# Attention and three 2D convolutions over 64 channels: the last channel's convolutions interleaved, an early split moved

**Trace summary.** How to read it: one execution, slowest core, us unless ns; L and a number is a source line. 1 busy time by engine, 2 the same in 40 slices (tenths; PEclk the granted TensorE clock), 3 DMA queues, 4 the chain that set the end, 5 groups by cost and what they waited for, 6 DMA issues and landing times.

```text
span 1410.0 us, 48049 instructions
## 1 busy us (share of the span) xinstructions
PE 1371.8 (97%) x12545; PEld 1250.3 (89%) x12545; DVE 1205.8 (86%) x4324; ACT 1167.8 (83%) x3710; POOL 1126.1 (80%) x1916
## 2 busy tenths in 40 slices
PE   5979999999999999999999999999999999999998
PEld 2538999999999999999999999999999999999987
DVE  4416999999999999999999999999999999999993
ACT  2547888888888888888888888888888888888882
POOL 0116888888889888988888888888898888888982
PEclk8998999999999999999999999999999999999999
DMA  9986888888888989889888888888888888888873
GB/s 341 407 341 137 173 186 183 186 176 181 185 182 180 186 179 195 171 189 183 190 174 188 178 188 178 187 182 185 176 187 182 183 185 183 183 186 181 182 154 61
DMA packets 184760, 269.86 MB, mean 191 GB/s; under 512 B 23585, under 2 KB 123809, under 8 KB 180641
## 3 DMA queue, kind: packets, MB, share of 16 engines
q1 hardware_dynamic: 184304, 268.98, 85.3%
q10 hardware_dynamic: 432, 0.59, 0.1%
HBM read 119.99 MB, written 17.37 MB: 97 GB/s over the span
## 4 chain that ended last, share of the span: by engine, by line
PE 84%; DMA 5%; SPq 3%; DVE 3%; issue 2%; POOL 2%; ACT 1%; POOLq 0%; DVEq 0%; ACTq 0%
PE C_bank L225 17%; PE T_bank L474 14%; PE C_bank L230 11%; PE S_bank L450 9%; PE A_bank L489 8%; PE C_bank L246 6%; PE A_bank L462 6%; PE A_bank L501 5%; PE A_bank L246 5%; SPq L264 3%; DMA pair_sb<-in_pairT 2%; DMA TP<-filters_dram 2%; PE T_bank L398 1%; DMA XT<-in_xT 1%; POOL PR L1297 1%
## 5 line engine op out<-in xcount | busy, mean ns | idle before, releaser
L1297 POOL TENSOR_SCALAR PR<-PR,inv_sum 128x256 f32<-128x256 f32 x1024 | 510.6, 518 | 89.2 <-DVE inv_sum L1049 52.8
L752 ACT ACTIVATE PR<-PR,neg_max 128x256 f32<-128x256 f32 x1024 | 511.4, 505 | 19.7 <-DVE neg_max L1031 16.4
L1031 DVE CUSTOM_DVE_ANT_0 PR<-S_bank,PB 128x256 f32<-128x256 f32 x1024 | 381.9, 417 | 83.2 <-PE S_bank L423 40.1
L474 PE MATMUL T_bank<-ident_sb,PR 128*128 128x128 f32 x2048 | 275.1, 276 | 5.3 <-POOL PR L1297 3.0
L225 PE MATMUL C_bank<-TXS,XS 128*128 128x256 f32 x1134 | 256.6, 315 | 4.7 <-ACT XS L792 2.3
L225 PE MATMUL C_bank<-TYS,US 128*128 128x256 f32 x1134 | 249.8, 310 | 0.1
L474 PEld LDWEIGHTS T_bank<-ident_sb,PR 128*128 128x128 f32 x2048 | 230.4, 141 | 12.7 <-POOL PR L1297 10.9
L766 ACT COPY PT<-T_bank 128x512 f32<-128x512 f32 x384 | 213.8, 590 | 31.5 <-PE T_bank L474 31.4
L752 ACT ACTIVATION_READ_ACCUMULATOR PR<-PR,neg_max 128x1 f32 x1024 | 197.7, 193 | 0.0
L450 PE MATMUL S_bank<-STACK 128*128 128x256 f32 x1008 | 190.2, 300 | 0.3 <-DMA STACK<-QKS 0.2
L225 PEld LDWEIGHTS C_bank<-TXS,XS 128*128 128x128 f32 x1134 | 172.9, 190 | 6.5 <-issue 5.3
(11 more groups left out here) (90 smaller groups left out, 2740.9 us busy)
## 6 DMA issues: line engine op xcount, KB each, us to landing
STACK<-QKS SPq DMA_DIRECT2D x1008, 128.0 KB, 2.4
TP<-filters_dram SPq DMA_DIRECT2D x192, 256.0 KB, 5.0
pair_sb<-in_pairT SPq DMA_DIRECT2D x32, 1024.0 KB, 8.8
XT<-in_xT SPq DMA_DIRECT2D x64, 256.0 KB, 5.4
XR<-in_x SPq DMA_DIRECT2D x64, 256.0 KB, 4.7
out<-OUT SPq DMA_DIRECT2D x64, 256.0 KB, 4.9
W<-in_w SPq DMA_DIRECT2D x4, 256.0 KB, 9.8
filters_dram<-taps ACTq DMA_DIRECT2D x3, 192.0 KB, 9.9
```

The lines of the kernel that those rows point to most:

```text
L474: last = nc.tensor.transpose(T_bank[h % 2][:, j * L + b * P:j * L + (b + 1) * P], PR[:, h, b, j * P:(j + 1) * P], ident_sb[:, :])
L752: nc.scalar.activation(PR[:, h, b, :], PR[:, h, b, :], ACT.Exp, bias=neg_max[:, h, b:b + 1], scale=-1.0, accum_out=row_sum[:, h, b:b + 1]) ...
L1031: nc.vector.tensor_tensor_reduce(out=PR[:, h, b, :], in0=S_bank[h % 2][:, b * L:(b + 1) * L], in1=PB[:, h, b, :], scale=-1.0, scalar=3.0e3 ...
L1297: nc.gpsimd.tensor_scalar(PR[:, h, b, :], PR[:, h, b, :], inv_sum[:, h, b:b + 1], 1.0, ALU.mult, ALU.mult).then_inc(norm_done, 1)
```

**Timings so far.**

| what | value |
|---|---|
| time, median of 3 (lowest, highest) | 1405.02 us (1403.04 to 1407.68) |
| profiled execution, its span | 1411.76 us, 1410.0 us |
| TensorE (PE) busy | 1371.8 us, 97% of the span |
| VectorE (DVE), ScalarE (ACT), GpSimd (POOL) busy | 86%, 83%, 80% |
| mean granted TensorE clock | 0.991 of full speed |

**Computes.**

```python
scores = einsum('bnihd,bnjhd->bnhij', q, k) / sqrt(Hd) + pb[:, None]   # 8 heads of 32
attn = softmax(scores); attn_out = einsum('bnhij,bnjhd->bnihd', attn, v) @ Wo + bo
x = layer_norm(msa + attn_out) * gamma + beta
...
k_f = rfft2(k, s=(512, 512)) / 512; u_f = rfft2(x, s=(512, 512))       # three layers
y = irfft2(u_f * k_f, s=(512, 512))[..., :256, :256]
x = y + x * bias[:, None, None]
```

**Modification.** Three things. The last channel's convolutions use their own tiles (space of the pair bias PB, loaded after the last maximum) and the banks S_bank0 and S_bank1, with their own semaphores, and every engine has a written-out order for the last steps, in which these products stand between those of the channel before; the dummy products are gone. The load of the last channel's x is issued ahead of these tiles. At the head, GpSimd splits channel 2's x^T after channel 0's normalisations.

```diff
+        TP_last = [PB[:, layer, :, :] for layer in range(LAYERS)]
+        X_last, U_last, OUT_last = (PB[:, LAYERS + u, :, :] for u in range(3))
...
+                if is_last(n - 3):
+                    next_x(n - 3)
+                if starts(n - 4, 1) and not is_last(n - 4):
                     next_toeplitz(n - 4, 1)
+                if is_last(n - 3):
+                    sp.wait_ge(max_done, 16 * N)
+                    for layer in range(LAYERS):
+                        sp.dma_start(TP_last[layer], toeplitz_windows(N - 1, layer)).then_inc(last_toep_loaded[layer], 16)
...
-            def keep_busy(products, columns=D):
-
-                for _ in range(products):
-                    nc.tensor.matmul(S_bank[0][:, 0:columns], WS[:, 0, 0, 0, 0:P], WS[:, 1, 0, 0, 0:columns],
-                                     start=True, stop=True)
+            def last_conv(layer, side):
+
+                if side == 0:
+                    pe.wait_ge(max_done, 16 * N)
+                    pe.wait_ge(last_toep_loaded[layer], 16)
+                    if layer == 0:
+                        pe.wait_ge(x1_ready, 2 * N)
+                    else:
+                        pe.wait_ge(x_last, layer)
+                else:
+                    pe.wait_ge(u_last, layer + 1)
+                image = U_last if side else X_last if layer else X1
+                plain_product(S_bank[side], image[:, 0, :], image[:, 1, :], TP_last[layer][:, side, :], c_last)
...
-                if isinstance(m, int) and 6 * m + 2 * layer >= 6 * (N - 2) + 4:
-                    pe.wait_ge(max_done, 16 * N)
-                    if m == N - 2:
-                        keep_busy(8, P)
-                    else:
-                        keep_busy(0 if layer + side == 0 else 5 if side else 7)
...
-            over_channels(pe, first_steps, step, 0, 3)
+            def last_steps():
...
+                conv(N - 3, 2, 0)
+                attend(N - 1)
+                conv(N - 3, 2, 1)
+                conv(N - 2, 0, 0)
+                project_out(N - 1)
+                conv(N - 2, 0, 1)
+                last_conv(0, 0)
+                conv(N - 2, 1, 0)
+                last_conv(0, 1)
+                conv(N - 2, 1, 1)
+                last_conv(1, 0)
+                last_conv(1, 1)
+                conv(N - 2, 2, 0)
+                last_conv(2, 0)
+                conv(N - 2, 2, 1)
+                last_conv(2, 1)
+
+            over_channels(pe, first_steps, step, last_steps, 0, 3)
...
+            def last_copy_u(layer):
+
+                act.wait_ge(c_last, 2 * layer + 1)
+                nc.scalar.copy(U_last.rearrange("p k l -> p (k l)"), S_bank[0][:, :]).then_inc(u_last, 1)
...
+            def last_image(layer):
+
+                dve.wait_ge(c_last, 2 * layer + 2)
+                nc.vector.scalar_tensor_tensor((OUT_last if layer == LAYERS - 1 else X_last).rearrange("p b d -> p (b d)"),
+                                               (X_last if layer else X1[:, :, :]).rearrange("p b d -> p (b d)"),
+                                               cbias_sb[:, layer, N - 1:N], S_bank[1][:, :],
+                                               ALU.mult, ALU.add).then_inc(x_last, 1)
...
-            for n in range(3):
+            for n in range(2):
                 split_xt_high(n)
                 split_xt_low(n)
-                if n == 1:
-                    for h in range(H):
-                        normalise(0, h, (0,))
+            for h in range(H):
+                normalise(0, h, (0,))
...
                 normalise(0, 7)
+                split_xt_high(2)
+                split_xt_low(2)
                 bias_x(0)
                 normalise(1, 0)
...
+            def last_steps():
...
+                normalise(N - 1, 7)
+                toeplitz_x_low(N - 3, 2)
+                deviation(N - 2)
+                toeplitz_x_low(N - 2, 0)
+                toeplitz_high(N - 3, 2)
+                toeplitz_low(N - 3, 2)
+                toeplitz_high(N - 2, 0)
+                toeplitz_high(N - 2, 1)
+                toeplitz_low(N - 2, 1)
+                bias_x(N - 1)
+                toeplitz_low(N - 2, 0)
+                deviation(N - 1)
+                toeplitz_high(N - 2, 2)
+                toeplitz_x_low(N - 2, 1)
+                toeplitz_low(N - 2, 2)
+                toeplitz_x_low(N - 2, 2)
```

More of the change, by code:

```diff
@@ L107, in build @@
         U = sb("U", [P, L])
-        U_last = sb("U_last", [P, B, L])
         US = sb("US", [P, 2, L], f32r)
@@ L144, in build @@
         out_stored = sem("out_stored")
+        last_toep_loaded = [sem(f"last_toep_loaded{l}") for l in range(LAYERS)]
+        c_last, u_last, x_last = sem("c_last"), sem("u_last"), sem("x_last")
         q_done, q_ready = sem("q_done"), sem("q_ready")
@@ L190, in is_first, with over_channels @@
             return isinstance(channel, int) and channel == 0
-        def over_channels(eng, first_steps, step, ahead, behind):
+        def over_channels(eng, first_steps, step, last_steps, ahead, behind):
             first_steps()
@@ L197, in over_channels @@
                 step(n)
-            for n in range(N - ahead, N + behind):
-                step(n)
+            last_steps()
         def wait(eng, s, value):
@@ L265, in stack, with toeplitz_windows @@
                               QKS[32 * c:32 * c + 32, parts, :, :].bitcast(fp32)).then_inc(stack_loaded[c], 16)
+        def toeplitz_windows(n, layer):
+            return bass.AP(tensor=filters_dram.tensor, offset=filters_dram.offset + n * PAD + layer * P * PAD,
+                          ap=[[1, P], [HALF * PAD, 2], [1, L]])
         def load_toeplitz(eng, n, layer):
-            src = bass.AP(tensor=filters_dram.tensor, offset=filters_dram.offset + n * PAD + layer * P * PAD,
-                          ap=[[1, P], [HALF * PAD, 2], [1, L]])
-            eng.dma_start(TP[:, layer, :, :], src).then_inc(toep_loaded[layer], 16)
+            eng.dma_start(TP[:, layer, :, :], toeplitz_windows(n, layer)).then_inc(toep_loaded[layer], 16)
         block = ctx.enter_context(nc.Block())
@@ L343, in store @@
                     return
-                sp.wait_ge(x_ready, 3 * m + 3)
+                if is_last(m):
+                    sp.wait_ge(x_last, LAYERS)
+                else:
+                    sp.wait_ge(x_ready, 3 * m + 3)
                 sp.dma_start(out[bass.ds(m, 1), :, :].rearrange("a (b p) d -> p (a b) d", p=P),
-                             OUT[:, :, :]).then_inc(out_stored, 16)
+                             (OUT_last if is_last(m) else OUT)[:, :, :]).then_inc(out_stored, 16)
             def step(n):
-                if starts(n - 4, 1):
+                if starts(n - 4, 1) and not is_last(n - 4):
                     next_toeplitz(n - 4, 0)
@@ L358, in step @@
                     next_stack(n - 2, 2)
-                if starts(n - 4, 1):
+                if is_last(n - 3):
+                    next_x(n - 3)
+                if starts(n - 4, 1) and not is_last(n - 4):
                     next_toeplitz(n - 4, 1)
+                if is_last(n - 3):
+                    sp.wait_ge(max_done, 16 * N)
+                    for layer in range(LAYERS):
+                        sp.dma_start(TP_last[layer], toeplitz_windows(N - 1, layer)).then_inc(last_toep_loaded[layer], 16)
                 if starts(n - 2, 2):
                     next_stack(n - 2, 3)
-                if starts(n - 3, 1):
+                if starts(n - 3, 1) and not is_last(n - 3):
                     next_x(n - 3)
-                if starts(n - 4, 1):
+                if starts(n - 4, 1) and not is_last(n - 4):
                     next_toeplitz(n - 4, 2)
@@ L371, in first_steps @@
                     step(n)
-            over_channels(sp, first_steps, step, -1, 5)
+            def last_steps():
+                for n in range(N + 1, N + 5):
+                    step(n)
+            over_channels(sp, first_steps, step, last_steps, -1, 5)
             sp.wait_ge(out_stored, 16 * N)
@@ L544, in conv @@
                         pe.wait_ge(qks_step, min(last_q, 4 * N) if isinstance(m, int) else last_q)
[L545 to L548, removed]
                     pe.wait_ge(xs_high, 3 * m + (layer + 1))
@@ L556, in conv @@
                         wait(pe, x_ready, 3 * m)
-                    if is_last(m):
-                        plain_product(C_bank[1], U_last[:, 0, :], U_last[:, 1, :], TP[:, layer, 1, :], c_done)
-                        return
                     pe.wait_ge(tys_step[layer], 2 * m + 2)
@@ L689, in step @@
                 conv(n - 3, 2, 1)
-            over_channels(pe, first_steps, step, 0, 3)
+            def last_steps():
+                conv(N - 3, 0, 0)
+                scores(N - 1, 2)
+                scores(N - 1, 3)
+                attend(N - 2)
+                scores(N - 1, 4)
+                conv(N - 3, 0, 1)
+                transposes(N - 1, 0)
+                scores(N - 1, 5)
+                scores(N - 1, 6)
```

(123 more changed lines are left out.)

**Effect.** Run time stayed within half a per cent, down by 0.37%.

| | before | changed | ratio, 95% interval |
|---|---|---|---|
| time, median of 12 runs (lowest, highest) | 1407.27 us (1403.04 to 1411.25) | 1402.04 us (1399.51 to 1410.60) | 0.9963 [0.9951, 0.9976] |
| changed kernel, compared once more | 1408.5 us (9 runs) | 1399.55 us (5 runs) | 0.9946 [0.9928, 0.9963] |

By the ratios, the change makes the kernel faster by 5.2 us in the first comparison (3.4 to 6.9 us by the interval) and by 7.6 us in the second. The forecast was 8.5 us less than 1405.0 us. The direction holds, the gain was forecast too large, and 1402.04 lies just above the range's 1402.0. The kernel before had a median of 1405.02 us in the three runs that the forecast started from and 1407.27 us in twelve.

A forecast was written before the change was run, and what follows sets the result against it. TensorE was taken as the limit in the middle (97% of the span busy), with gains only at head and tail, where it waits: 1405.0 - 2.5 - 2 - 4 = 1396.5 us, range 1391.5 to 1402.

The forecast's parts named there:

- The wait at the head: Head: with GpSimd's channel 2 splits behind the normalisations, TensorE's 2.78 us wait nearly goes, gaining 2.5 us.
- gaps in GpSimd's work: Head: GpSimd has gaps enough for the 1.9 us of splits before channel 2's projection needs them.
- The clock at the head: Head: if the shorter gap keeps TensorE's clock up for part of some 13 us at 0.50, 2 us more.
- The tail: Last channel: interleaving starts projection about 2 us and convolutions about 4 us earlier and fills waits; 4 us gain.
- The strongest argument against the change: Last two channels: late splits cost 3 us per layer, clock halves without dummies; 1412 us; chance of slower 0.05.
- The starting point: Whole kernel: the time before the change, 1405.0 us, from which the forecast gains were subtracted.

**Why the prediction was too large.**

The main cause of the gain is that TensorE, the limit of the kernel, waits less at the head and runs no dummy products at the tail. At the head, moving GpSimd's splits of channel 2's x^T behind channel 0's normalisations took away 2.78 us of idle time, and the stretch from the first scores of channel 0's second half to channel 2's projection went from 18.8 to 15.3 us; alone, this part took the kernel from 1408.97 to 1406.09 us (ratio 0.9978). At the tail, the other channel's products stand where TensorE had waited or run dummy products. From channel 62's attention to the end 6.67 us of dummies went; 1.35 us of longer products and 1.8 us of more idle time came; and the time went from 49.5 to 46.0 us. Alone, this part took the kernel from 1408.97 to 1405.63 us (ratio 0.9980). The traces give 3.5 + 3.5 = 7.0 us, the two parts timed alone 5.9 by their ratios, and the whole 5.2 and 7.6 us in two comparisons. The forecast was 8.5 us.

- The wait at the head: 2.5 us were forecast for the splits, from the 2.78 us that TensorE's first transposes waited, and 2.8 came. The loop, limited by TensorE, passed it on: with this part alone the attention of channel 5 started 3.6 us earlier. The forecast's gaps in GpSimd's work were just wide enough: the splits ended 0.05 us ahead of channel 2's projection, and with this part alone the projection waited 0.92 us for them.
- The clock at the head: 2 us more were forecast in case the shorter gap kept the clock up for part of the stretch. This is the step that failed. The granted clock fell to 0.50 with the wait gone, and earlier (at 103.4 us in place of 104.9), for about 10 us. In the kernel before the fall came inside the wait, and the forecast took it to depend on the wait; it does not need it. With the waits of the last chunks ahead filled, so that TensorE was busy for 4.89 of 5 us, the clock fell all the same, and so it did with dummy products between the scores. Only 0.7 us were gained beyond the wait, as the half-clock stretch became shorter (about 10 us in place of 13.5), and this is no fixed gain: in a second trace of the changed kernel it was about 13.5 us again and the stretch took 16.5 us, 2.3 less than before; with the head's part alone it was about 7 us and the stretch took 14.6.
- The tail: 4 us were forecast; 3.5 us came in the trace and 2.8 us timed alone. Its terms were off in both directions. The last channel's convolutions started 5.6 us earlier, not 4, but then took 18.6 us to the end in place of 16.5. Of these 2.1 us, 1.4 are the clock's: with the dummy products gone TensorE waited 4.27 us for the last layer norm on VectorE, and the granted clock was 0.62 in the 4.1 us behind. With 34 dummy products in that wait the clock stayed at 1.00, the first two products took 2.55 us in place of 3.98, and the tail 44.7 us. The Trainium skill, "TensorE: Matmul & The Clock Gate", section "HAM oscillation — how this bites in real kernels", tells of a kernel in which TensorE waited so long for a transfer between its pieces of work that each piece started at the half clock. The tail of this trace agrees in the main (0.62 in the window behind the wait), but the clock was still at 1.00 when the products began and fell about 0.9 us later.
- The strongest argument against the change, a time of 1412 us, named the clock's fall in the tail, and it came, but for some 3 us only. The waits for GpSimd's late splits that it also needed did not come: from channel 62's attention on, the longest wait for a split is 0.30 us, and once the last channel's products run, only one wait of 0.68 us stands in the trace, for ScalarE's copy.
- The starting point: 1405.0 us came from three runs; twelve gave 1407.3. The same 8.5 us below that would be 1398.8 us, so about 2 of the 5.5 us between forecast and result are the base, and 3.3 the gain.

The span of the profiled executions fell by 12.3 us, but 4.8 of these lie in the loop, whose code was not changed and which took from 1138.3 to 1145.3 us in eight traces of this kernel and its variants. By the medians, 7.0 of the 12.3 us belong to the executions that were profiled: the one of the kernel before lies 4.5 us above its median, that of the changed kernel 2.5 us below. Whether the change also speeds the loop up a little stays open.

**What to carry to other kernels.**

Count a wait that is taken away by its own row, and count nothing for a clock that happens to be low beside it until a run has shown that the wait lowers it. When dummy products are taken out of a tail, look for the longest wait that they leave behind: here 4.27 us of idle TensorE cost 1.4 us more through the clock. When two profiles are subtracted, do it stretch by stretch, since the same loop differed by up to 7 us between single traces, and look where each profiled execution lies among the timed ones.

**What the runs showed of the hardware.**

TensorE's clock fell to half in a stretch in which the engine was busy almost without a gap: with three products of 128 x 256 added behind each of the head's scores and its first transposes, TensorE was busy for 4.99 of 5 us from 100 to 105 us, and the granted clock was 0.53 and 0.50 in the next two stretches of 5 us. In all eight traces it fell in this stage of 32-row scores and transposes, about 2 to 5 us after the first scores, and stayed low for about 7 to 17 us.
